# Counting the lower digits of a sort by pairs of half digits, in a graph-network kernel on one Trainium2 core

## Chip, cores and metric

The kernel runs on one core of one Trainium2 chip. The metric is the device time of one execution in microseconds (us), from the first to the last instruction and the little that lies around them; lower is better. PE is TensorE, DVE is VectorE, ACT is ScalarE, POOL is GpSimd and SP is SyncE; PEld is the weight load of TensorE.

## What is computed

Four graph-network layers run over 50,000 nodes of 256 features and 25,000 edges, each followed by a residual and a layer norm. Every layer gathers node rows by one end of the edges and sums them by the other end:

```python
edge_index = jnp.stack([src, dst])
x = _layernorm(x + _L0_gnn_ref(x, edge_index, edge_weight, W_l, b_l, W_r), axis=-1)   # mean over dst
x = _layernorm(x + _L1_gnn_ref(x, edge_index, edge_type_16, ...), axis=-1)            # 16 relations, twice
x = _layernorm(x + _L2_gnn_ref(x, edge_index, W, b), axis=-1)                         # mean over src
x = _layernorm(x + _L3_gnn_ref(x, edge_index, ...), axis=-1)                          # GCN, then attention
# inside each layer
agg = jax.ops.segment_sum(msgs[src], dst, num_segments=n)
```

The kernel therefore needs the edges sorted by `dst` and, as a second list, by `src`. It sorts them itself, before the first layer. This sort, and the preparation ahead of it, is all that the change touches.

## The kernel before

The program is a row of blocks. Inside a block each engine has its own hand-written instruction stream, the streams meet through semaphores, and a block ends when all engines have come to its end.

**First blocks.** A first block makes constants on POOL (`ones`, `ident`, `iota` and others, lines 309 to 326), and then DVE makes six selection columns `sel` (lines 334 to 337). A second block writes a small key from `edge_key` into DRAM: POOL issues eight tiny transfers (line 355) so that the semaphores `scattered` stand at a first count, SP issues thirteen more, and ACT raises some 70 semaphores by one.

**Sort pass "lo".** A node number has 16 bits; the radix sort has two passes of 8 bits. The 25,600 edge slots lie as 128 partitions by T = 200 columns, for LISTS = 2 lists (keyed by `dst` and by `src`). `sort_pass("lo", 0, ...)` does this in order:

1. SP loads the columns, DVE makes records and keys, the lower digits `dig` and the upper digits `dig_upper` (lines 484 to 493).
2. *Counting loop.* For each of 400 columns DVE compares `iota` with the digit and writes a one-hot row of 256 (line 498), and PE multiplies it with a matrix of ones into PSUM (line 592), so that in the end each partition holds how often each of the 256 digits occurs. Slots are handed back and forth with `count_hot_ready` (which is `msg_ready`) and `hot_used` (`product`). One more matmul with zeros closes the sum (line 593).
3. DVE copies the totals (line 508), scans them to start positions `base_lo` (lines 510, 511), and PE puts these into PSUM (line 596).
4. *Rank loop.* For each of 400 columns the one-hot row is made again, PE adds up positions, DVE reads the position off (line 527), ACT turns it into an index (line 568) and POOL scatters 128 records by an indirect DMA (line 635). In the same loop PE counts pairs of upper and lower digit (line 608) for later use.

**Sort pass "hi"** loads what pass "lo" has written and does the rank loop again with the upper digit; the start positions come from the pair counts, so it has no counting loop. Weight preparation is spread over its parts. After it come `prepare_both` and the edge and node passes, each waiting for what the ones before have written to DRAM.

Of the kernel before, what the change touches and what calls it, by code (L numbers as in the profile page):

```python
# [48 lines left out]
def gnn_kernel(nc, A, out):  # L49
# [19 lines left out]
    with ctx:  # L69
# [123 lines left out]
        sel = sb("sel", [P, 6], F32, wt)  # L193

# [109 lines left out]
        with ExitStack() as tmp:  # L304
            block = tmp.enter_context(nc.Block(no_gpsimd_drain=True))

            @block.gpsimd
            def _(pool):
                pool.memset(rel_raw[:, :, :], 0.0).then_inc(pool_step.sem, 1)
                pool.memset(ones[:, :], 1.0)  # L310
                pool.memset(onesb[:, :], 1.0)
                pool.memset(eps_col[:, 0:1], EPS / 4)
                pool.memset(eps_col[:, 1:2], EPS)
                pool.memset(zero_b[:, :], 0.0)
                pool.memset(no_sum[:, :], 0.0)
                pool.memset(b_l0[:, D:DW], 0.0)
                pool.iota(iota[:, :], [[1, D]], base=0, channel_multiplier=0, allow_small_or_imprecise_dtypes=True)
                pool.iota(rel_iota[:, :], [[0, 3], [1, 32]], base=0, channel_multiplier=0, allow_small_or_imprecise_dtypes=True)
                pool.iota(part[:, :], [[0, 1]], base=0, channel_multiplier=1, allow_small_or_imprecise_dtypes=True).then_inc(pool_step.sem, 1)
                pool.wait_ge(pool_step.sem, 2)  # L320
                pool.affine_select(ident[:, :], ones[:, :], [[-1, P]], ALU.is_equal, 0.0, base=0, channel_multiplier=1)
                pool.affine_select(identb[:, :], onesb[:, :], [[-1, P]], ALU.is_equal, 0.0, base=0, channel_multiplier=1)
                pool.affine_select(lower[:, :], ones[:, :], [[1, P]], ALU.is_gt, 0.0, base=0, channel_multiplier=-1)
                pool.affine_select(lowerb[:, :], onesb[:, :], [[1, P]], ALU.is_gt, 0.0, base=0, channel_multiplier=-1)
                pool.affine_select(restb[:, :], onesb[:, :], [[-1, P]], ALU.is_ge, 0.0, base=0, channel_multiplier=1)
                pool.affine_select(upper[:, :], ones[:, :], [[-1, P]], ALU.is_gt, 0.0, base=0, channel_multiplier=1).then_inc(pool_step.sem, 1)
            pool_step.close(3)

            @block.vector
            def _(dve):  # L330
                dve.wait_ge(pool_step.sem, 3)

                for k in range(3):
                    link(dve, dve.tensor_scalar(sel[:, k:k + 1], part[:, :], float(k), None, ALU.is_equal))
                    link(dve, dve.tensor_scalar(sel[:, 3 + k:4 + k], part[:, :], 32.0 * k, None, ALU.is_ge))
                for k in range(2):
                    link(dve, dve.tensor_tensor(sel[:, 3 + k:4 + k], sel[:, 3 + k:4 + k], sel[:, 4 + k:5 + k], ALU.subtract))


# [3 lines left out]
        with ExitStack() as tmp:  # L343
            edge_key = sb("edge_key", [1, 4], F32, tmp)
            block = tmp.enter_context(nc.Block(no_gpsimd_drain=True))

            @block.vector
            def _(dve):
                dve.memset(edge_key[:, :], -1.0).then_inc(ready.sem, 1)

            @block.gpsimd
            def _(pool):
                pool.wait_ge(ready.sem, ready.at(1))
                for k, c in enumerate(primed_dma):
                    pool.dma_start(first_round[k:k + 1, :], edge_key[:, :]).then_inc(c.sem, 16)
                for c in primed_dma:
                    pool.wait_ge(c.sem, 16)
                    c.close(16)
# [7 lines left out]
            @block.sync  # L366
            def _(sp):
                sp.wait_ge(ready.sem, ready.at(1))
                for k, c in enumerate(stored):
                    sp.dma_start(first_round[SLOTS + k:SLOTS + k + 1, :], edge_key[:, :]).then_inc(c.sem, 16)  # L370
                for a in (by_dst, by_src):
                    for r in (0, EP + 1):
                        sp.dma_start(a[r:r + 1, :], edge_key[:, :]).then_inc(cleared.sem, 16)
                for c in stored:
                    sp.wait_ge(c.sem, 16)
                    c.close(16)
                sp.dma_start(seg_s[EP:EP + P, :], no_sum[:, 0:D]).then_inc(cleared.sem, 16)
                sp.wait_ge(cleared.sem, cleared.at(80))
# [10 lines left out]
        def sort_pass(name, digit, targets):  # L389
# [9 lines left out]
            count_hot_ready = msg_ready  # L399
# [7 lines left out]
            with ExitStack() as tmp:  # L407
# [16 lines left out]
                else:  # L424
# [9 lines left out]
                    pn = tmp.enter_context(nc.psum_tensor("pn", [P, LISTS, 512], F32))  # L434
                n_load = 2 * LISTS if digit else 3 * (1 + (RESTE > 0))
                counting = 0 if digit else ROUNDS
# [32 lines left out]
                def _(dve):  # L469
# [44 lines left out]
                    for part_no, (a, b) in enumerate(splits):  # L514
                        with dve.Fori(a, b) as i:
                            for t in range(TURNS):
                                for j in range(LISTS):
                                    k = j * TURNS + t
                                    dve.wait_ge(hot_used[k].sem, hot_used[k].at(i + counting))
# [11 lines left out]
                    if not digit:  # L531
                        dve.wait_ge(pe_step.sem, pe_step.at(2))
# [7 lines left out]
                        dve.wait_ge(pe_step.sem, pe_step.at(3))  # L540
# [34 lines left out]
                def _(pe):  # L575
# [64 lines left out]
                for k in range(SLOTS):  # L640
                    for c in (places_ready, hot_ready, rank_ready, record_ready, to_ready):
                        c[k].close(ROUNDS)
                    hot_used[k].close(counting + ROUNDS)
                    count_hot_ready[k].close(counting)
                    scattered[k].close(16 * ROUNDS)
                pe_step.close(5 if digit else 3)
# [1015 lines left out]
```

## Time and profile before

| | |
|---|---|
| Median of 3 runs | 6621.0 us (6618.45 to 6622.93) |
| The profiled execution's own time | 6627.66 us |
| Its span, first to last instruction | 6625.9 us |
| Busy share of the span | PE 66%, DVE 67%, ACT 40%, POOL 71% |
| Mean granted clock of TensorE | 0.807 of full |

The profiled execution is one of several and lies 6.7 us above the median of the others. The sort stages are the first 1,160 us of the span; shares over the whole span say little of them, so they are read by stretches.

### The profile page before, as it was taken

How to read it: one execution, taken by the hardware profiler on the slowest of the kernel's cores; microseconds unless marked ns; L12 is line 12 of the kernel's file. 1: busy time of each engine (PE TensorE's matmuls, PEld its weight loads, DVE VectorE, ACT ScalarE, POOL GpSimd, SP SyncE). 2: the span in 40 equal slices, each digit the busy share in tenths (PEclk: the TensorE clock that was granted, in tenths of full speed). 3: DMA queues.
4: the chain of work that ended last, by engine and by line, in shares of the span. 5: the costliest groups of instructions: out<-in, count | busy, mean ns of one | idle time of the engine just before them, and what ended most of it. 6: DMA issues, size and time to landing. Idle time of an engine off the chain costs nothing. (4 is left out here: it accounts for less than half of the span.)

```text
span 6625.9 us, 99978 instructions
## 1 busy us (share of the span) xinstructions
PE 4401.3 (66%) x20833; PEld 3167.5 (48%) x20833; DVE 4419.9 (67%) x12139; ACT 2629.0 (40%) x6481; POOL 4711.2 (71%) x4787
## 2 busy tenths in 40 slices
PE   7776544498998988989989989000008880005998
PEld 3222111377786767777767767000007770004666
DVE  8666554777888865559867766455436666666776
ACT  1332222355663223332245555344433332333555
POOL 2776777376777877778877757777677767776664
PEclk9676555799999999999999999555559995557999
DMA  1001000367995458874499966888668884557998
GB/s 20 2 2 12 2 2 8 106 203 258 312 310 166 143 185 304 304 248 143 141 351 394 393 219 199 283 298 305 207 199 299 308 288 142 154 153 272 365 353 292
DMA packets 559149, 1382.32 MB, mean 209 GB/s; under 512 B 162837, under 2 KB 321234, under 8 KB 559042
## 3 DMA queue, kind: packets, MB, share of 16 engines
q1 hardware_dynamic: 296066, 577.08, 26.2%
q0 software_dynamic: 206240, 496.20, 25.6%
q10 hardware_dynamic: 56736, 308.03, 11.4%
q14 instruction: 90, 0.74, 0.0%
q8 instruction: 17, 0.28, 0.0%
HBM read 911.44 MB, written 469.46 MB: 208 GB/s over the span
## 5 line engine op out<-in xcount | busy, mean ns | idle before, releaser
L1143 POOL DMA_INDIRECT in_n<-seg_s,ends_d x1173 | 1146.2, 977 | 375.9 <-issue 347.9
L1199 ACT COPY xT_n<-ps_n 128x512 f32<-128x512 f32 x975 | 509.2, 594 | 1372.9 <-PE ps_n L1160 1372.9
L1143 POOL DMA_INDIRECT in_n<-seg_d,ends_d x782 | 755.4, 966 | 305.7 <-issue 223.9
L1173 PE MATMUL ps_n<-w_g,xT_n 128*128 128x256 f32 x3128 | 763.2, 395 | 54.5 <-DVE u_n L1283 53.8
L1173 PE MATMUL ps_n<-w_root,xT_n 128*128 128x256 f32 x3128 | 762.4, 394 | 49.2 <-DVE u_n L1302 48.6
L1212 ACT ACTIVATE u_n<-u_n,scale_n 128x256 f32<-128x256 f32 (+1 forms) x1552 | 790.6, 595 | 1.5 <-ACT u_n L1212 1.5
L1173 PEld LDWEIGHTS ps_n<-w_g,xT_n 128*128 128x128 f32 x3128 | 585.0, 194 | 184.7 <-issue 96.1
L1173 PEld LDWEIGHTS ps_n<-w_root,xT_n 128*128 128x128 f32 x3128 | 585.0, 194 | 176.4 <-issue 97.7
L1302 DVE TENSOR_TENSOR u_n<-ps_n,in_n 128x512 f32<-128x512 f32 x588 | 402.9, 685 | 383.3 <-DMA in_n<-seg_s,ends_d 237.3
L1160 PE MATMUL ps_n<-ident,in_n 128*128 128x128 f32 x3910 | 487.1, 275 | 87.8 <-DVE in_n L1263 43.5
L635 POOL DMA_INDIRECT sorted_lo<-outrec_lo,to_lo x400 | 386.8, 967 | 222.0 <-ACT to_lo L568 188.5
L1018 PE MATMUL ps_e<-acc_e,carry_d 128*128 128x256 f32 (+1 forms) x8 | 3.3, 499 | 789.5 <-DVE acc_e L936 788.8
L915 DVE TENSOR_TENSOR prod_e<-ps_e,msg_e 128x512 f32<-128x512 f32 x800 | 512.8, 683 | 14.8 <-ACT msg_e L890 7.9
L1160 PEld LDWEIGHTS ps_n<-ident,in_n 128*128 128x128 f32 x3910 | 452.7, 142 | 123.4 <-DVE in_n L1263 44.9
L1325 DVE BATCH_NORM_STATS2 stats_n<-u_n 128x6 f32<-128x512 f32 (+1 forms) x784 | 496.6, 688 | 2.4
L835 POOL DMA_INDIRECT rows_e<-x,gather_d x400 | 381.7, 954 | 142.2 <-issue 81.5
L1143 POOL DMA_INDIRECT in_n<-seg_s,ends_s x391 | 390.4, 999 | 121.3 <-issue 118.8
L890 ACT ACTIVATE msg_e<-rows_e,w_rel 128x256 f32<-128x256 f32 x400 | 203.0, 508 | 536.1 <-DMA rows_e<-y,gather_d 269.0
L1173 PE MATMUL ps_n<-w_wr,xT_n 128*128 128x256 f32 x1564 | 363.5, 390 | 43.7 <-DVE u_n L1302 43.3
L1007 PE MATMUL ps_e<-prod_e,ident 128*128 128x256 f32 x1600 | 380.9, 381 | 0.0
L1018 PEld LDWEIGHTS ps_e<-acc_e,carry_d 128*128 128x128 f32 x8 | 1.4, 218 | 791.1 <-DVE acc_e L936 790.0
L1597 PE MATMUL ps_att<-att_diag,ones 128*128 128x128 f32 x4 | 1.2, 461 | 535.5 <-DVE att_diag L1534 535.5
(370 smaller groups left out, 10156.1 us busy)
## 6 DMA issues: line engine op xcount, KB each, us to landing
in_n<-x SPq DMA_DIRECT2D x195, 768.0 KB
in_n<-x SPq DMA_DIRECT2D x130, 780.0 KB
x<-u_n ACTq DMA_DIRECT2D x130, 768.0 KB
y<-u_n ACTq DMA_DIRECT2D x130, 768.0 KB
in_n<-y SPq DMA_DIRECT2D x130, 768.0 KB
seg_s<-acc_e SPq DMA_DIRECT2D x600, 128.0 KB
seg_d<-res_e SPq DMA_DIRECT2D x400, 130.0 KB, 3.0
x<-u_n ACTq DMA_DIRECT2D x65, 780.0 KB
```

The costliest lines, as they stand in the source:

```text
L635: pool.indirect_dma_start(out=targets[j][:, :], out_offset=bass.IndirectOffsetOnAxis(ap=to[:, k:k + 1], axis=0), in_=out_rec[:, k, :], in_ ...
L835: pool.indirect_dma_start(out=rows[:, k, :], out_offset=None, in_=table[:, :], in_offset=bass.IndirectOffsetOnAxis(ap=o.gather[:, n:n + 1] ...
L890: act.activation(msg[:, k, :], rows[:, k, 0:D], ACT.Copy, scale=w).then_inc(msg_ready[k].sem, 1)
L915: ins = dve.tensor_tensor(prod[:, k % BUFS, h * 512:(h + 1) * 512].rearrange("p (i b o) -> p i b o", i=2, o=4), rel_ps[:, 2 * (k % 2) + h, ...
L1007: ins = pe.matmul(out_ps[:, k % BUFS, :], ident[:, :], src[:, j * D:(j + 1) * D], start=(j == 0), stop=(j == parts - 1))
L1143: pool.indirect_dma_start(out=inp[s][0][0:pp, q, :], out_offset=None, in_=ins[0][0][:, :], in_offset=bass.IndirectOffsetOnAxis(ap=o.ends[0 ...
L1160: last = pe.transpose(turn_ps[:, g, z:z + pp], inp[s][1][0:pp, 2 * g + q, c * P:(c + 1) * P], ident[0:pp, 0:pp])
L1173: last = pe.matmul(out_ps[0:pp, g, q * D:(q + 1) * D], xT[:, s % 2, g, z:z + pp], matrix[:, c, :], start=(bias is None and c == 0), stop=( ...
L1199: last = act.copy(xT[:, s % 2, g, 0:m * D], turn_ps[:, g, 0:m * D])
L1212: last = act.activation(u[s][0:pp, q, 0:D], u[s][0:pp, q, 0:D], ACT.Identity, bias=scale[0:pp, s, q, 1:2], scale=scale[0:pp, s, q, 0:1])
L1302: dve.tensor_tensor(us[0:pp, a:b, :], o_ps, ag[0:pp, a:b, 0:D], ALU.add).then_inc(row_ready[g].sem, 1)
L1325: last = dve.bn_stats(stats[0:pp, s, 6 * g:6 * g + 6], two)
```

## The change

Two things change.

*The counting.* The lower digit is split into two half digits of 4 bits. DVE makes the half digits (two integer operations of 128 x 400 and one cast of 128 x 800), and then four wide comparisons, each of 128 x 200 x 16 elements, write a one-hot row of 16 for each column: list 0 upper half, list 0 lower half, list 1 upper half, list 1 lower half. In each comparison one operand is the half digit repeated 16 times (a step of 0 in the innermost dimension) and the other is `nibble_iota` repeated 200 times. PE takes eight columns at a time: the 128 x 128 block of upper halves is the stationary operand and that of lower halves the moving one, and 25 such matmuls per list are added up. Only the eight 16 x 16 blocks on the diagonal belong to one column with itself. DVE keeps these with `block_mask`, sums the eight blocks (a reduction over a step of 16), and spreads the rows over 16 x 16 with `nibble_mask`; one fp32 matmul with ones per list then gives all partitions the 256 totals. From there on the code is as before.

*The first blocks.* The two blocks become one. POOL makes `no_sum` and `ones`, issues its eight small transfers, makes the other constants and the two new ones, and waits for the transfers at its end. DVE writes `edge_key` first and makes `nibble_mask` and `sel` when POOL has signalled the last constant.

```diff
             @block.gpsimd
             def _(pool):
+                pool.memset(no_sum[:, :], 0.0)
+                pool.memset(ones[:, :], 1.0).then_inc(pool_step.sem, 1)
+                pool.wait_ge(ready.sem, ready.at(1))
+                for k, c in enumerate(primed_dma):
+                    pool.dma_start(first_round[k:k + 1, :], edge_key[:, :]).then_inc(c.sem, 16)
+                pool.memset(rel_raw[:, :, :], 0.0)
...
+                pool.affine_select(upper[:, :], ones[:, :], [[-1, P]], ALU.is_gt, 0.0, base=0, channel_multiplier=1).then_inc(pool_step.sem, 1)
+                for c in primed_dma:
+                    pool.wait_ge(c.sem, 16)
+                    c.close(16)
+            pool_step.close(4)
...
                 dve.memset(edge_key[:, :], -1.0).then_inc(ready.sem, 1)
+                dve.wait_ge(pool_step.sem, 4)
+                link(dve, dve.tensor_reduce(nibble_mask[:, :], ident[:, :].rearrange("p (k a) -> p a k", a=16), AX.X, ALU.add))
...
+                        link(dve, dve.tensor_scalar(nibble_i[:, :, 0, :], dig_i[:, :, :], 4, None, ALU.logical_shift_right))
+                        link(dve, dve.tensor_scalar(nibble_i[:, :, 1, :], dig_i[:, :, :], 15, None, ALU.bitwise_and))
+                        link(dve, dve.tensor_copy(nibble[:, :, :, :], nibble_i[:, :, :, :]))
...
-                        with dve.Fori(0, ROUNDS) as i:
-                            for t, j in ORDER:
-                                k = j * TURNS + t
-                                dve.wait_ge(hot_used[k].sem, hot_used[k].at(i))
-                                one_hot(i, t, j, count_hot_ready)
-                        dve.wait_ge(pe_step.sem, pe_step.at(1))
-                        link(dve, dve.tensor_copy(total[:, :, :], ph[:, 0, 1, :].rearrange("p (j d) -> p j d", j=LISTS)))
+                        for j in range(LISTS):
+                            for h in range(2):
+                                link(dve, dve.tensor_tensor(nibble_hot[:, j, h],
+                                                            nibble[:, j, h, :].rearrange("p (t a) -> p t a", a=1).broadcast_to([P, T, 16]),
+                                                            nibble_iota[:, :].rearrange("p (t a) -> p t a", t=1).broadcast_to([P, T, 16]), ALU.is_equal))
+                            marks["nibbles", j] = chain.base
+                        for j in range(LISTS):
+                            dve.wait_ge(pe_step.sem, pe_step.at(1 + j))
+                            link(dve, dve.tensor_tensor(pairs_count[:, j, :], ph[:, j, 1, 0:P], block_mask[:, :], ALU.mult))
+                            link(dve, dve.tensor_reduce(pairs_sum[:, j, :], pairs_count[:, j, :].rearrange("p (k b) -> p b k", b=16), AX.X, ALU.add))
+                            link(dve, dve.tensor_tensor(pairs_row[:, j], ...))
+                        marks["pairs"] = chain.base
+                        dve.wait_ge(pe_step.sem, pe_step.at(3))
+                        link(dve, dve.tensor_copy(total[:, :, :], ph[:, :, 2, 0:D]))
...
-                        pe.matmul(ph[:, 0, 1, :], identb[:, :], both(zero_b), start=True, stop=False)
-                        with pe.Fori(0, ROUNDS) as i:
-                            for t, j in ORDER:
-                                k = j * TURNS + t
-                                pe.wait_ge(count_hot_ready[k].sem, count_hot_ready[k].at(i + 1))
-                                pe.matmul(ph[:, 0, 1, j * D:(j + 1) * D], onesb[:, :], hot[:, k, :], start=False, stop=False).then_inc(hot_used[k].sem, 1)
-                        pe.matmul(ph[:, 0, 1, :], identb[:, :], both(zero_b), start=False, stop=True).then_inc(pe_step.sem, 1)
+                        for j in range(LISTS):
+                            pe.wait_ge(chain.sem, marks["nibbles", j])
+                            for a in range(0, T, 8):
+                                ins = pe.matmul(ph[:, j, 1, 0:P], nibble_hot[:, j, 0, a:a + 8, :].rearrange("p t a -> p (t a)"),
+                                                nibble_hot[:, j, 1, a:a + 8, :].rearrange("p t a -> p (t a)"), start=(a == 0), stop=(a + 8 == T))
+                            ins.then_inc(pe_step.sem, 1)
+                        pe.wait_ge(chain.sem, marks["pairs"])
+                        for j in range(LISTS):
+                            ins = pe.matmul(ph[:, j, 2, 0:D], ones[:, :], pairs_row[:, j].rearrange("p a b -> p (a b)"), start=True, stop=True)
+                        ins.then_inc(pe_step.sem, 1)
                         pe.wait_ge(chain.sem, marks["base"])
```

On DVE, in pass "lo" of the kernel before, the digits are followed by the counting loop; the body has eight comparisons like the last row here and runs 50 times:

```order
L489 TENSOR_SCALAR digi_lo<-key_lo 128x400
L490 CAST dig_lo<-digi_lo 128x400
L492 TENSOR_SCALAR digi_lo<-key_lo 128x400
L493 CAST dig_upper<-digi_lo 128x400
L502 UNCONDITIONAL_BRANCH
L502 ISA
L498 ISA
L498 TENSOR_SCALAR hot_lo<-iota,dig_lo 128x256
```

The same place on DVE after the change, from the half digits to the copy of the totals:

```order
L496 TENSOR_SCALAR nibble_i<-digi_lo 128x2x200
L497 TENSOR_SCALAR nibble_i<-digi_lo 128x2x200
L498 CAST nibble<-nibble_i 128x800
L499 TENSOR_SCALAR digi_lo<-key_lo 128x400
L500 CAST dig_upper<-digi_lo 128x400
L511 TENSOR_TENSOR nibble_hot<-nibble,nibble_iota 128x3200 x4
L517 TENSOR_TENSOR pairs_count<-ph_lo,block_mask 128x128
L518 TENSOR_REDUCE pairs_sum<-pairs_count 128x16
L519 TENSOR_TENSOR pairs_row<-pairs_sum,nibble_mask 128x256
```

The 400 looped comparisons are gone; three conversions, four wide comparisons and two groups of three small operations (the second, for list 1, follows the rows shown) stand there now.

On PE, at the same place of pass "lo", the kernel before has this, from the clearing of the pair counts to the start positions:

```order
L586 MATMUL pn<-zero_b,identb 128x512 x2
L587 MATMUL ph_lo<-zero_b,identb 128x512
L588 UNCONDITIONAL_BRANCH
L588 ISA
L592 MATMUL ph_lo<-hot_lo,onesb 128x256 x8
L588 REGISTER_ALU
L588 COMPARE_AND_BRANCH
L593 MATMUL ph_lo<-zero_b,identb 128x512
L596 MATMUL ph_lo<-base_lo,ident 128x256 x2
```

After the change PE has this there:

```order
L602 MATMUL pn<-zero_b,identb 128x512 x2
L606 MATMUL ph_lo<-nibble_hot 128x128 x50
L611 MATMUL ph_lo<-pairs_row,ones 128x256 x2
L615 MATMUL ph_lo<-base_lo,ident 128x256 x2
L617 UNCONDITIONAL_BRANCH
```

The loop of 400 matmuls and the two that clear and close it are replaced by 50 matmuls in a straight line and two fp32 ones.

## Rows read from the trace of the kernel before

**Rows 1.** Timeline, first 16 us: start, duration, engine, line, work, idle before it.

```profile
0.83 1.80 POOL L309 MEMSET rel_raw<- 96x2048 f32 x1 [0.29 <-POOLq L1652]
2.57 0.20 POOL L310 MEMSET ones<- 128x128 f32 x1
3.17 0.32 POOL L315 MEMSET no_sum<- 128x260 f32 x1
5.49 0.28 POOL L326 TENSOR_SCALAR_AFFINE_SELECT upper<-ones 128x128 f32<-128x128 f32 x1
6.93 0.35 DVE L337 TENSOR_TENSOR sel<-sel 128x1 f32<-128x1 f32 x2
7.91 0.06 DVE L349 MEMSET edge_key<- 1x4 f32 x1 [0.62 <-PEq L304]
8.35 4.36 POOL L355 DMA_DIRECT2D first_round<-edge_key  x8 [2.58 <-DVEq L343]
15.10 0.23 DVE L472 MEMSET raw<- 128x200 int32 x1 [7.13 <-PEq L343]
```

**Rows 2.** Timeline, from the digits to the first scatter of pass "lo".

```profile
25.88 0.37 DVE L492 TENSOR_SCALAR digi_lo<-key_lo 128x400 int32<-128x400 int32 x1
26.29 0.37 DVE L493 CAST dig_upper<-digi_lo 128x400 f32<-128x400 int32 x1
26.75 25.54 SPq L226 DMA_DIRECT2D rel_raw<-in_L_gnn_W_dram x24
...
27.00 78.54 DVE L498 TENSOR_SCALAR hot_lo<-iota,dig_lo 128x256 bf16<-128x256 bf16 x400 [0.35 <-DVE dig_upper L493]
...
105.82 0.38 PE L593 MATMUL ph_lo<-zero_b,identb 128*128 128x512 bf16 x1
106.24 0.69 DVE L508 COPY total<-ph_lo 128x512 f32<-128x512 f32 x1 [0.70 <-PE ph_lo L593]
...
109.17 2.07 PE L596 MATMUL ph_lo<-base_lo,ident 128*128 128x256 f32 x4 [2.96 <-DVE base_lo L511]
...
113.09 1.06 POOL L635 DMA_INDIRECT sorted_lo<-outrec_lo,to_lo  x1 [100.38 <-ACT to_lo L568]
```

**Rows 3.** Line 635, scatters of both passes: ns min/median/max, first and last start.

```profile
L635 POOL DMA_INDIRECT sorted_lo<-outrec_lo,to_lo x400: 954/958/1744, 113.1 to 619.8; - x134
L635 POOL DMA_INDIRECT by_dst<-outrec_hi,to_hi x200: 954/958/2732, 640.5 to 1151.5; - x100
```

**Rows 4.** Timeline, first operation of the preparation behind both passes.

```profile
1162.07 0.51 DVE L694 TENSOR_TENSOR same_d<-cur_pd,prv_pd 128x200 f32<-128x200 f32 x1 [26.48 <-DMA nxt_pd<-by_dst]
```

**Rows 5.** Timeline of DVE in that preparation, operations like the new ones.

```profile
1164.97 0.36 DVE L704 TENSOR_REDUCE f_pd<-inhead_pd 128x1 f32<-128x200 f32 x1
...
1168.15 0.35 DVE L713 SCALAR_TENSOR_TENSOR carry_d<-ph_pd,cur_pd,lower 128x128 f32<-128x128 f32 x1 [1.40 <-PE ph_pd L767]
...
1194.17 3.70 DVE L731 TENSOR_TENSOR sameC_pd<-inhead_pd,runs_pd 128x3400 f32<-128x3400 f32 x1
...
1214.80 5.86 DVE L738 TENSOR_REDUCE f_pd<-V_pd 128x200 f32<-128x3200 f32 x1
```

**Rows 6.** Groups by line, DVE: a cast to bf16 and a two-operand operation, 2048 wide.

```profile
L274 DVE TENSOR_TENSOR rel_raw<-rel_raw,rel_hi 96x2048 f32<-96x2048 f32 x1 | 2.3, 2290 | 0.0
...
L273 DVE CAST rel_hi<-rel_raw 96x2048 bf16<-96x2048 f32 x1 | 1.2, 1218 | 0.0
```

**Rows 7.** Timeline of PE: bf16 matmuls of 128 columns, each with new weights.

```profile
1542.78 0.33 PE L1184 MATMUL rel_ps<-identb,rel_one 128*96 128x128 bf16 x3
...
2035.13 0.77 PE L1184 MATMUL rel_ps<-identb,rel_one 128*96 128x128 bf16 x5 [7.36 <-ACT rel_hot L1231]
```

**Rows 8.** Windows: us, busy (instructions) of PE, PEld, DVE, ACT, POOL, granted clock, DMA.

```profile
250.00:300.00 50.00, 40.45 (x159) 15.09 (x157) 32.48 (x156) 17.27 (x85) 37.91 (x40) 0.57 0.03 2
850.00:900.00 50.00, 25.77 (x80) 8.10 (x78) 28.76 (x123) 11.46 (x80) 37.81 (x41) 0.50 0.03 2
...
2035.00:2037.00 2.00, 0.77 (x5) 0.55 (x5) 0.32 (x2) 1.74 (x5) 0.00 (x0) 0.50 0.97 393
```

More of the change, by code:

```diff
@@ L302, in weights_on_tensor @@
             ins.then_inc(pe_step.sem, 1)
[L304 to L337, printed above, removed]
         primed_dma = scattered
@@ L345, in gnn_kernel, with _ @@
             block = tmp.enter_context(nc.Block(no_gpsimd_drain=True))
+            @block.gpsimd
+            def _(pool):
+                pool.memset(no_sum[:, :], 0.0)
[4 more added lines that the diff above has]
+                pool.memset(rel_raw[:, :, :], 0.0)
+                pool.memset(onesb[:, :], 1.0)
+                pool.memset(eps_col[:, 0:1], EPS / 4)
+                pool.memset(eps_col[:, 1:2], EPS)
+                pool.memset(zero_b[:, :], 0.0)
+                pool.memset(b_l0[:, D:DW], 0.0)
+                pool.iota(nibble_iota[:, :], [[1, 16]], base=0, channel_multiplier=0, allow_small_or_imprecise_dtypes=True)
+                pool.iota(iota[:, :], [[1, D]], base=0, channel_multiplier=0, allow_small_or_imprecise_dtypes=True)
+                pool.iota(rel_iota[:, :], [[0, 3], [1, 32]], base=0, channel_multiplier=0, allow_small_or_imprecise_dtypes=True)
+                pool.iota(part[:, :], [[0, 1]], base=0, channel_multiplier=1, allow_small_or_imprecise_dtypes=True).then_inc(pool_step.sem, 1)
+                pool.wait_ge(pool_step.sem, 2)
+                pool.affine_select(block_mask[:, :], ones[:, :], [[-16, 8], [0, 16]], ALU.is_ge, 0.0, base=0, channel_multiplier=1).then_inc(pool_step.sem, 1)
+                pool.affine_select(ident[:, :], ones[:, :], [[-1, P]], ALU.is_equal, 0.0, base=0, channel_multiplier=1)
+                pool.affine_select(identb[:, :], onesb[:, :], [[-1, P]], ALU.is_equal, 0.0, base=0, channel_multiplier=1)
+                pool.affine_select(lower[:, :], ones[:, :], [[1, P]], ALU.is_gt, 0.0, base=0, channel_multiplier=-1)
+                pool.affine_select(lowerb[:, :], onesb[:, :], [[1, P]], ALU.is_gt, 0.0, base=0, channel_multiplier=-1)
+                pool.affine_select(restb[:, :], onesb[:, :], [[-1, P]], ALU.is_ge, 0.0, base=0, channel_multiplier=1)
+                pool.wait_ge(pool_step.sem, 3)
+                pool.affine_select(block_mask[:, :], block_mask[:, :], [[16, 8], [0, 16]], ALU.is_ge, 0.0, base=15, channel_multiplier=-1)
+                pool.affine_select(upper[:, :], ones[:, :], [[-1, P]], ALU.is_gt, 0.0, base=0, channel_multiplier=1).then_inc(pool_step.sem, 1)
+                for c in primed_dma:
+                    pool.wait_ge(c.sem, 16)
+                    c.close(16)
@@ L349, in _ @@
                 dve.memset(edge_key[:, :], -1.0).then_inc(ready.sem, 1)
[L351 to L358, printed above, removed]
+                dve.wait_ge(pool_step.sem, 4)
+                link(dve, dve.tensor_reduce(nibble_mask[:, :], ident[:, :].rearrange("p (k a) -> p a k", a=16), AX.X, ALU.add))
+                for k in range(3):
+                    link(dve, dve.tensor_scalar(sel[:, k:k + 1], part[:, :], float(k), None, ALU.is_equal))
+                    link(dve, dve.tensor_scalar(sel[:, 3 + k:4 + k], part[:, :], 32.0 * k, None, ALU.is_ge))
+                for k in range(2):
+                    link(dve, dve.tensor_tensor(sel[:, 3 + k:4 + k], sel[:, 3 + k:4 + k], sel[:, 4 + k:5 + k], ALU.subtract))
             @block.scalar
@@ L434, in sort_pass @@
                     pn = tmp.enter_context(nc.psum_tensor("pn", [P, LISTS, 512], F32))
+                    nibble = sb("nibble", [P, LISTS, 2, T], BF16, tmp)
+                    nibble_i = sb("nibble_i", [P, LISTS, 2, T], I32, tmp)
+                    nibble_hot = sb("nibble_hot", [P, LISTS, 2, T, 16], BF16, tmp)
+                    pairs_count = sb("pairs_count", [P, LISTS, P], F32, tmp)
+                    pairs_sum = sb("pairs_sum", [P, LISTS, 16], F32, tmp)
+                    pairs_row = sb("pairs_row", [P, LISTS, 16, 16], F32, tmp)
+                    assert T % 8 == 0
                 n_load = 2 * LISTS if digit else 3 * (1 + (RESTE > 0))
-                counting = 0 if digit else ROUNDS
                 marks = {}
@@ L518, in _ @@
                                     k = j * TURNS + t
-                                    dve.wait_ge(hot_used[k].sem, hot_used[k].at(i + counting))
+                                    dve.wait_ge(hot_used[k].sem, hot_used[k].at(i))
                                     if not digit:
@@ L642, in sort_pass @@
                         c[k].close(ROUNDS)
-                    hot_used[k].close(counting + ROUNDS)
-                    count_hot_ready[k].close(counting)
+                    hot_used[k].close(ROUNDS)
                     scattered[k].close(16 * ROUNDS)
-                pe_step.close(5 if digit else 3)
+                pe_step.close(5)
         sort_pass("lo", 0, sorted_lo)
```

12 lines of the change are left out of this document (9 added, 3 removed).

## The prediction

> **What bounds the kernel now.** No single engine bounds the whole span, so I read the first 1,160 us stretch by stretch. I began with the timeline of the first 16 us [rows 1]: the two opening blocks follow one another. POOL makes constants until 5.77 us, DVE's `sel` is ready at 7.28, the second block starts at 7.91, POOL's eight small transfers are issued by 12.71, and only at 15.10 does pass "lo" begin on DVE. Next, the timeline up to the first scatter [rows 2]: the digits are ready at 26.66 us (26.29 + 0.37), the counting loop fills DVE from 27.00 to 105.54, PE closes the sum, and DVE copies the totals at 106.24. During these 79.6 us (106.24 - 26.66) nothing else of the program moves on: POOL's first scatter comes at 113.09, after 100.38 us without work. The loop is bound by DVE: 400 comparisons in 78.54 us are 0.196 us each, back to back, without a gap in the row. So the counting loop lies on the path with all of its length.
>
> Behind it I read the line of the scatters [rows 3]. 400 of them start between 113.1 and 619.8 us, 1.270 us apart, of which 0.958 is the scatter itself. That is the pace of the rank loop, and it doesn't depend on when the loop begins. The next stage then waits for what the scatters wrote: the preparation's first DVE operation sat idle 26.48 us, ended by the load of `by_dst` [rows 4]. Work is handed on by data from stage to stage, and I found nothing that waits for a time of its own; a us saved ahead of the rank loop should thus arrive at the end.
>
> **What the change takes away.** The stretch from the digits to the copy of the totals, 79.6 us [rows 2].
>
> **What it puts there instead**, in the order in which DVE and PE must do it.
>
> *Conversions.* Two integer operations of 128x400 and a cast of 128x800. The two of 128x400 in the trace start 0.41 us apart [rows 2]; I take 0.4, 0.4 and 0.6 (between the 0.37 of half the width and twice that), together 1.4 us; bounds 1.2 and 1.6.
>
> *Four wide comparisons.* Each has two operands, 3,200 elements per partition, one of them a repeated value. The nearest row is line 731, where DVE multiplies 3,400 elements, with a value repeated along the innermost dimension, in 3.70 us [rows 5]; 3,200 would be 3.48, with a gap of 0.04 to the next, 3.53, and four 14.1 us. That row is fp32 and the new operation bf16, so both ends are needed. Lower end: a bf16 cast of 2,048 takes 1.22 us where the two-operand fp32 operation of the same width takes 2.29 [rows 6], 0.53 of it; at that rate four are 7.6 us. Upper end: the slowest row of this width, a reduction over strided elements, took 5.86 us for 3,200 [rows 5]; four would be 23.6 us. I take 14.1: line 731 is the only row that has two operands and a repeated value.
>
> *PE, 25 matmuls per list.* Those of list 0 begin after two comparisons, 7 us before DVE is through with list 1, and are hidden there; so are DVE's three small operations for list 0, which run while PE works on list 1 (uncovered they would be 1.3 us). What stands on the path is list 1. Matmuls of 128 columns in bf16 with new weights each are in line 1184: five in 0.77 us after an idle time of 7.36 us, three in 0.33 within dense work [rows 7]. In the window of the first the granted clock is 0.50 [rows 8], that is 1.2 GHz. PE will have stood idle for long here, so I go by the slow row: 25 are at most five times 0.77 = 3.9 us, and since each group carries one drain, I take 3.3 with both hand-overs. Bounds: 3.9, and 1.3, which is 25 x 128 columns at 2.4 GHz.
>
> The Trainium skill (TensorE: Matmul & The Clock Gate, "Back-to-back issue gap") gives about 81 ns per matmul for a sustained stream of weight load and matmul at 128 columns. By it 25 would be 2.0 us, an estimate, and the total 1.3 us lower; the slow row shows 0.15 us per matmul, drain included, and no run here has 25 in a row.
>
> *DVE, three operations for list 1.* A two-operand one of 128 elements from PSUM, 0.35 (line 713); a reduction of 128, 0.36 for 200 in line 704; and one of 256, which line 713 plus 128 elements at line 731's rate puts at 0.48 [rows 5]. With gaps 1.3 us; bounds 0.9 and 1.6.
>
> *Two fp32 matmuls of 256 columns.* Line 596 is the same shape and count: 2.07 us [rows 2], with hand-over 2.1. I keep it as the upper bound too; at the higher clock half of it, 1.1.
>
> Sum: 1.4 + 14.1 + 3.3 + 1.3 + 2.1 = 22.2 us in place of 79.6, **57.4 us less**.
>
> *The first blocks.* POOL starts at 0.83 again, makes `no_sum` and `ones` (0.5 us), and issues the eight transfers in 4.36 [rows 1] as soon as DVE has written the key, so until some 5.7 or 6.0. The other constants took from 0.83 to 5.77 less those 0.5, 4.5 us; the two new masks and the small iota add three operations of at most 0.28 each. POOL ends near 11.0. Then DVE needs a reduction (0.4) and `sel`, which took from 5.77 to 7.28, 1.5 us; with the 0.62 us that the block's end cost before, pass "lo" starts at 13.6 instead of 15.10, **1.5 us less**. The landing of POOL's transfers, which was on the path before, now lies beside the making of constants. Bounds: nothing, and 2.5 us, if the masks cost less and the key comes at once.
>
> Together 58.9 us. The profiled execution lay 6.7 us above the median; its own 6627.66 would become 6568.8, and the median of 6621.0 becomes **6562.1 us**. With all lower bounds the stretch is 12.1 us and the gain 67.5 + 2.5 = 70, a time of 6551; with all upper bounds it is 32.8 us, the gain 46.8, and the time 6574.
>
> **Edits that I cost at nothing.** The rank loop gets the same instructions with smaller counts to wait for. ACT's wait for the digits ends 1.4 us later; its first work is covered by the 80 us that become 22. The loads of weights, which SP issues until 52.3 us [rows 2], now end about when the first scatter starts, near 54 us; they share the DMA engines, but a scatter's slot is needed again only eight scatters, 10 us, later.
>
> **Rivals.**
>
> *The comparisons run at the rate of a bf16 cast.* Then they cost 7.6 us rather than 14.1, and the time is 6555.6. For it: all three tiles are bf16. Against it: one operand repeats each value 16 times, and the only row with such an operand has the full price. Chance 0.06. The Trainium skill (VectorE: DVE Perf Modes, "The perf-mode tier table") puts a two-operand operation on bf16 in SBUF at twice the rate of fp32, which is this rival. Its page Vector Engine (DVE) Microarchitecture Reference, section 5.1, asks that all operands step by one element for it, which a repeated value doesn't; line 731, in fp32, can't show which holds.
>
> *The repeated reads cost as much as the strided reduction.* Comparisons 23.6 us, time 6571.6. For it: line 738 shows that an access pattern can nearly double a price. Against it: line 731 has a repeated operand and no such price. Chance 0.06.
>
> *The rank loop loses its pace* (the other side). The counting loop kept PE busy right up to the rank loop; without it PE could stay at its lower clock, and PE, not POOL, would set the pace. Each 0.1 us per scatter costs 40 us: 1.42 us per scatter would eat up the whole gain, and at 1.45 the time would be 6562 + 400 x 0.18 = 6634, slower. Against it: at a granted clock of 0.57 PE is busy 40.45 of 50 us in the rank loop and POOL still makes its 40 scatters; scaled to 0.50 that is at most 46.1 of 50, which still fits. The "hi" pass ran at 0.50 with 41 scatters [rows 8]. Chance 0.03.
>
> *The gain is taken back by a later wait*, so that the time stays near 6621. It would need a stage bound to something that starts early and ends late, such as the weight loads; they are issued by 52.3 us and the rank loop alone runs on for 500 us. Chance 0.02.
>
> **How the numbers follow.** The forecast has the remaining 0.83, with a range of its own from 6556 to 6568: 4.5 us is the spread of the runs shown, and the rest the PE and block terms. The range from 6551 to 6574 takes in the bounds of the unknown costs and with them both rivals on the comparisons. About 0.2%, 13 us, is what a measurement of this kernel can tell from no change. Faster by more than that are the forecast, both rivals on the comparisons and half of the rank-loop case, whose loss may be small: 0.96; within it 0.02; slower 0.02.
>
> **What would show it.** In the changed kernel's profile: four rows of 128x3200 on DVE of 3.5 us each; two trains of 25 matmuls of about 3 us, the first during the third comparison; the copy of the totals near 47 us; the first scatter near 54 us, and 1.27 us from one to the next; pass "lo" starting on DVE near 13.6 us; and everything behind the rank loop earlier by nearly the same 59 us. It is wrong if the comparisons show another price, if the spacing of the scatters grows, or if a later stage starts less early than the rank loop ends.

## The result and the profile after

| | before | after |
|---|---|---|
| Median | 6619.73 us (4 runs, 6615.49 to 6622.93) | 6562.05 us (4 runs, 6556.15 to 6566.86) |
| Ratio after to before, 95% interval | | 0.9913 (0.9901 to 0.9925) |
| Profiled execution | 6627.66 us | 6556.15 us |

The change makes the kernel 57.7 us faster. Forecast were 6562.1 us and a gain of 58.9; the time lies in the range.

The timeline of the changed kernel's start, to be laid beside [rows 1], has the same columns:

```profile
0.82 0.31 POOL L316 MEMSET no_sum<- 128x260 f32 x1 [0.29 <-POOLq L1670]
0.88 0.06 DVE L348 MEMSET edge_key<- 1x4 f32 x1 [0.88 <-PEq L1670]
...
1.38 4.32 POOL L320 DMA_DIRECT2D first_round<-edge_key  x8
...
10.66 0.28 POOL L340 TENSOR_SCALAR_AFFINE_SELECT upper<-ones 128x128 f32<-128x128 f32 x1
10.98 0.37 DVE L351 TENSOR_REDUCE nibble_mask<-ident 128x16 f32<-128x128 f32 x1 [10.03 <-POOL upper L340]
...
12.50 0.35 DVE L356 TENSOR_TENSOR sel<-sel 128x1 f32<-128x1 f32 x2
...
13.52 0.23 DVE L476 MEMSET raw<- 128x200 int32 x1 [0.66 <-PEq L310]
```

POOL ends at 10.94 (forecast 11.0) and pass "lo" begins at 13.52 (forecast 13.6). What stands last in the block is now the last constant and DVE's work behind it; before, it was the landing of POOL's transfers.

Next the counting stretch of the changed kernel, which answers to [rows 2]:

```profile
25.02 0.58 DVE L498 CAST nibble<-nibble_i 128x800 bf16<-128x800 int32 x1
...
26.04 0.37 DVE L500 CAST dig_upper<-digi_lo 128x400 f32<-128x400 int32 x1
26.44 14.07 DVE L511 TENSOR_TENSOR nibble_hot<-nibble,nibble_iota 128x3200 bf16<-128x3200 bf16 x4
...
33.51 2.85 PE L606 MATMUL ph_lo<-nibble_hot 128*128 128x128 bf16 x25 [19.06 <-DVE nibble_hot L511]
40.54 0.29 DVE L517 TENSOR_TENSOR pairs_count<-ph_lo,block_mask 128x128 f32<-128x128 f32 x1
...
40.56 2.85 PE L606 MATMUL ph_lo<-nibble_hot 128*128 128x128 bf16 x25 [4.20 <-DVE nibble_hot L511]
...
43.52 0.29 DVE L517 TENSOR_TENSOR pairs_count<-ph_lo,block_mask 128x128 f32<-128x128 f32 x1 [1.82 <-PE ph_lo L606]
43.84 0.37 DVE L518 TENSOR_REDUCE pairs_sum<-pairs_count 128x16 f32<-128x128 f32 x1
44.24 0.43 DVE L519 TENSOR_TENSOR pairs_row<-pairs_sum,nibble_mask 128x256 f32<-128x256 f32 x1
...
44.73 2.08 PE L611 MATMUL ph_lo<-pairs_row,ones 128*128 128x256 f32 x4 [1.32 <-DVE pairs_row L519]
46.91 0.69 DVE L524 COPY total<-ph_lo 128x512 f32<-128x512 f32 x1 [2.24 <-PE ph_lo L611]
...
53.66 1.09 POOL L654 DMA_INDIRECT sorted_lo<-outrec_lo,to_lo  x1 [42.72 <-ACT to_lo L584]
```

The first train of PE runs while DVE makes list 1's comparisons, and DVE's first group of small operations runs during the second train: only the second train, the second small group and the two fp32 matmuls lie behind the comparisons. From the last digit operation's end, 26.41, to the copy of the totals are 20.50 us; with the three conversions, which stand ahead of it and take 1.41, it is 21.9 in place of 79.6. The first scatter starts 59.4 us earlier than before.

Line 654 is line 635 of before, the scatters, and line 712 is line 694 [rows 3, 4]; the columns are ns min/median/max, then first and last start:

```profile
L654 POOL DMA_INDIRECT sorted_lo<-outrec_lo,to_lo x400: 954/958/1742, 53.7 to 558.7; - x134
L654 POOL DMA_INDIRECT by_dst<-outrec_hi,to_hi x200: 954/958/2733, 579.9 to 1090.6; - x100
L712 DVE TENSOR_TENSOR same_d<-cur_pd,prv_pd x1: 509/509/509, 1100.7 to 1100.7; 128x200 f32<-128x200 f32 x1
```

The scatters are 505.0 us / 399 = 1.266 us apart (1.270 before), and the preparation begins 61.4 us earlier; of the 2 us beyond 59.4, 1.7 are pass "lo"'s own scatters (506.7 us before). So the sort stages hand on what they saved.

### The profile page after: what moved, and what is told of

Read it like the earlier page. It is cut to its first block and busy times, and to the rows that moved or that the text cites. A ratio compares the mean times of both kernels' runs of the same rounds, so it can differ in the third digit from the quotient of the medians.

```text
span 6554.4 us, 97874 instructions
## 1 busy us (share of the span) xinstructions
PE 4339.9 (66%) x20485; PEld 3144.5 (48%) x20485; DVE 4359.5 (67%) x11753; ACT 2628.3 (40%) x6481; POOL 4694.3 (72%) x4790
## 5 line engine op out<-in xcount | busy, mean ns | idle before, releaser
L654 POOL DMA_INDIRECT sorted_lo<-outrec_lo,to_lo x400 | 385.2, 963 | 164.4 <-ACT to_lo L584 127.8
```

The source lines that it names most:

```text
L654: pool.indirect_dma_start(out=targets[j][:, :], out_offset=bass.IndirectOffsetOnAxis(ap=to[:, k:k + 1], axis=0), in_=out_rec[:, k, :], in_ ...
```

## The experiments

Theory A says that only the stretch ahead of the rank loop and the first blocks became shorter, and that this arrives at the end one for one. The rival, theory B, comes from the two profiled executions, which differ by 71.5 us and not by 59: later passes would gain too. Runs that were timed in rounds share one chip and one set of 15 runs of the kernel before (median 6618.64 us, 6606.05 to 6636.52), except the last.

**The changed kernel again**, unaltered.

> The changed kernel again, unaltered, beside the kernel before on this chip. Theory A (only the stretch ahead of the rank loop and the first blocks got shorter, by 59 us, and this arrives whole at the end): 59 us less than the kernel before, 54 to 64, ratio 0.991. Theory B (the two profiled executions differ by 71.5 us, so some 12 us come from later passes that the change makes shorter too): 71 us less, ratio 0.989. In the profile, theory A expects the conv and attention node passes to differ between executions of the same kernel by as much as they differ between before and after (10 us); theory B expects them again as short as in the first profile of the changed kernel.

Measured: 6560.81 us (5 runs, 6553.06 to 6567.84), ratio 0.9912 (0.9898 to 0.9927), 57.8 us less. This is theory A's number; 71 us would be a ratio of 0.9893, just outside the interval. The 12 us that the first profiles had beyond it lie mainly in the node pass behind the third layer, which loads rows by indirect DMA and uses no PE. A row for the whole of this pass from each of four kernels (us, busy time and instructions of PE, PEld, DVE, ACT and POOL, granted clock, DMA share, GB/s); first the kernel before:

```profile
4151.90:4660.30 508.40, 0.00 (x0) 0.00 (x0) 261.36 (x579) 209.17 (x439) 389.56 (x391) 0.50 0.88 299
```

The changed kernel:

```profile
4087.40:4586.20 498.80, 0.00 (x0) 0.00 (x0) 261.27 (x579) 210.35 (x441) 380.02 (x391) 0.50 0.89 304
```

The changed kernel with its comparisons made five times (below):

```profile
4151.70:4660.10 508.40, 0.00 (x0) 0.00 (x0) 261.07 (x579) 210.33 (x442) 389.61 (x390) 0.50 0.87 299
```

The version with merged first blocks and the old counting (below):

```profile
4150.80:4647.60 496.80, 0.00 (x0) 0.00 (x0) 261.60 (x579) 208.46 (x437) 378.01 (x390) 0.50 0.89 306
```

The pass takes 497 to 499 us at 304 to 306 GB/s or 508 at 299, and both lengths occur with either way of counting, so the counting doesn't decide it. Nor does the chip: the control and the version with five times the comparisons, 498.4 and 508.4 us, ran on one. But what theory A expected of the control's profile didn't come: its pass is as short as in the first profile of the changed kernel, and no one kernel was seen with both lengths; the other versions lie between 497 and 507. That two executions of one kernel can differ, by half as much, shows in another pass, the node pass of the first layer. The rows of the changed kernel in its first profile and in the control:

```profile
1457.50:1957.70 500.20, 456.72 (x2510) 404.48 (x2511) 426.52 (x953) 323.67 (x687) 381.33 (x391) 0.95 0.91 302
1457.60:1962.80 505.20, 459.69 (x2525) 406.90 (x2526) 427.30 (x955) 327.05 (x693) 386.42 (x390) 0.96 0.90 299
```

In all these passes POOL issues 391 loads one behind the other, with 0.31 us between them, and the length goes with the mean time of one load: 999 ns in the pass of 508.4 us, 974 in that of 498.8. Why the loads differ by 2% wasn't tried.

**The comparisons made five times.**

```diff
-                            for h in range(2):
+                            for h in 5 * (0, 1):
```

> Each wide comparison is made five times over instead of once: sixteen more of 3.52 us, 56.3 us more on DVE ahead of the rank loop, and nothing else changed. Theory A (what counts is only how long the stretch ahead of the rank loop is): the copy of the totals at 103 us, scatters still 1.27 us apart, and about the time of the kernel before less 3 us (ratio 0.999 to 1.000). Theory B (the 12 us more in the profiles come with the new kind of counting, through later passes): 15 us below the kernel before, ratio 0.998. A third way: with PE idle for 28 us more ahead of the rank loop, its scatters come slower, and the time is above that of before.

Measured: 6619.62 us (10 runs), ratio 1.000 (0.999 to 1.001). The rows of the timeline are the comparisons and the copy of the totals, and that of the line is the scatters:

```profile
26.55 70.47 DVE L511 TENSOR_TENSOR nibble_hot<-nibble,nibble_iota 128x3200 bf16<-128x3200 bf16 x20
...
103.42 0.69 DVE L524 COPY total<-ph_lo 128x512 f32<-128x512 f32 x1 [2.24 <-PE ph_lo L611]
```

```profile
L654 POOL DMA_INDIRECT sorted_lo<-outrec_lo,to_lo x400: 954/958/1747, 110.2 to 619.9; - x134
```

The 56.4 us come back in full: 59 us above the changed kernel on the same chip, with a spread of either that leaves some 6 us open. Theory B would have been 15 us lower than the kernel before, a ratio of 0.998, outside the interval. The third way falls too, though the rank loop is 509.7 us long, against 504 to 507 elsewhere: POOL's idle time behind the first scatter is 121.7 us in all, as in the changed kernel and, to 0.1, in the one before, and the 4.7 us more than in the changed kernel are in the scatters themselves (389.9 us of busy time against 385.2). POOL did not wait longer for PE, which had been busy for only 7.8 of the 77 us ahead of the loop.

**The first blocks alone, and the counting alone.** The one version has the new counting with the two old first blocks, the other the merged block with the old counting and no masks.

```diff
             def _(pool):
-                pool.memset(no_sum[:, :], 0.0)
-                pool.memset(ones[:, :], 1.0).then_inc(pool_step.sem, 1)
-                pool.wait_ge(ready.sem, ready.at(1))
-                for k, c in enumerate(primed_dma):
-                    pool.dma_start(first_round[k:k + 1, :], edge_key[:, :]).then_inc(c.sem, 16)
-                pool.memset(rel_raw[:, :, :], 0.0)
+                pool.memset(rel_raw[:, :, :], 0.0).then_inc(pool_step.sem, 1)
+                pool.memset(ones[:, :], 1.0)
...
+            block = tmp.enter_context(nc.Block(no_gpsimd_drain=True))
...
+                pool.wait_ge(ready.sem, ready.at(1))
+                for k, c in enumerate(primed_dma):
+                    pool.dma_start(first_round[k:k + 1, :], edge_key[:, :]).then_inc(c.sem, 16)
```

The lines are those of the first version against the changed kernel; the second makes the same move the other way in the kernel before.

> The new counting with the two first blocks as they were, the new constants made in the first. If the working is right, pass lo begins on DVE at 15.1 plus 0.5 for POOL's masks, 0.2 for the small iota and 0.4 for DVE's mask, 16.2 us instead of 13.5, and the time is 2.7 us above the changed kernel; the stretch from the digits to the copy of the totals stays at 20.5 us. If merging the blocks is worth nothing, pass lo begins at 13.5 to 14.2.

> The merged first block with the old counting loop and without the new constants. If the working is right, pass lo begins on DVE at 13.5 less 1.1 to 1.2 us for the masks, the iota and the reduction, 12.4 us; the counting stretch is again 79.6 us, and the time is 2.7 us below the kernel before, which a single time can't tell. If merging is worth nothing, pass lo begins near 15.1 less 0.

Measured, one time each: 6562.09 us for the counting alone, 6612.13 us for the blocks alone, beside 6628.99 for the kernel before on that chip. These times can't resolve 3 us; the rows can. With the old blocks:

```profile
6.50 0.36 DVE L340 TENSOR_REDUCE nibble_mask<-ident 128x16 f32<-128x128 f32 x1 [6.50 <-POOL upper L333]
...
16.29 0.23 DVE L485 MEMSET raw<- 128x200 int32 x1 [7.24 <-PEq L351]
```

With the merged block and without masks:

```profile
12.44 0.23 DVE L463 MEMSET raw<- 128x200 int32 x1 [0.67 <-PEq L307]
```

So merging alone is worth 2.7 us (15.10 to 12.44) and the new constants cost 1.1 of that back (13.52); both parts are as the expectations had them.

**The cover taken away.** PE starts list 0 only after all four comparisons.

```diff
-                            pe.wait_ge(chain.sem, marks["nibbles", j])
+                            pe.wait_ge(chain.sem, marks["nibbles", LISTS - 1])
```

> PE starts with list 0 only when DVE has made the comparisons of both lists, so that the first train of 25 matmuls loses its cover. If the cover is what the working says, the second train ends 2.9 us later and the copy of the totals comes 2.9 us later behind the digits (23.5 us instead of 20.5 behind the last digit operation); DVE's small operations for list 0 stay covered by the second train. If the second train had waited for something else anyway, nothing moves. The single time can't tell 3 us.

Measured (one time, 6563.29 us), rows of PE and the copy:

```profile
40.53 5.51 PE L606 MATMUL ph_lo<-nibble_hot 128*128 128x128 bf16 x50 [26.08 <-DVE nibble_hot L511]
...
47.37 1.13 PE L611 MATMUL ph_lo<-pairs_row,ones 128*128 128x256 f32 x4 [1.32 <-DVE pairs_row L519]
48.60 0.69 DVE L524 COPY total<-ph_lo 128x512 f32<-128x512 f32 x1 [1.29 <-PE ph_lo L611]
```

The copy comes 22.2 us behind the digits, 1.7 later and not 2.9. The second train does end 2.6 us later (46.04 against 43.41), but then the two fp32 matmuls take 1.13 us instead of 2.08: PE had no idle time between the trains, and comes out of them faster. The cover is worth less than its length, because what it leaves behind is a PE that stood idle. Yet the second train itself is hardly faster for following at once: the 50 matmuls take 5.51 us, 0.11 us each from the first to the last.

**PE kept busy between the trains**, by nine matmuls of zeros into a free bank.

```diff
+                            for _ in range(9 * j):
+                                pe.matmul(ph[:, 1, 0, :], identb[:, :], both(zero_b), start=True, stop=True)
                             pe.wait_ge(chain.sem, marks["nibbles", j])
```

> The changed kernel with nine matmuls of zeros (512 columns each, into a bank that is not in use) on PE between the two trains, so that PE does not stand idle for 4 us before list 1. Theory A (the trains and the fp32 matmuls are paced by TensorE's lower level after an idle time): the second train takes 1.4 to 1.7 us instead of 2.85 and the two fp32 matmuls 1.1 instead of 2.08, the copy of the totals comes 2.2 us earlier behind the digits (18.3 us instead of 20.5). Theory B (the train is paced by its weight loads, 0.103 us each, at either level): the second train stays at 2.6 to 2.9 us and only the fp32 matmuls gain, 1 us in all. A single time can't tell either.

Measured (one time, 6554.39 us), PE's rows and the copy:

```profile
33.51 2.85 PE L608 MATMUL ph_lo<-nibble_hot 128*128 128x128 bf16 x25 [19.05 <-DVE nibble_hot L511]
36.16 2.29 PE L605 MATMUL ph_lo<-zero_b,identb 128*128 128x512 bf16 x9
40.57 1.57 PE L608 MATMUL ph_lo<-nibble_hot 128*128 128x128 bf16 x25 [2.12 <-DVE nibble_hot L511]
43.45 1.13 PE L613 MATMUL ph_lo<-pairs_row,ones 128*128 128x256 f32 x4 [1.32 <-DVE pairs_row L519]
...
44.69 0.69 DVE L524 COPY total<-ph_lo 128x512 f32<-128x512 f32 x1 [1.29 <-PE ph_lo L613]
```

The same 25 matmuls take 1.57 us in place of 2.85, and the copy comes 18.3 us behind the digits. 25 x 128 columns in 2.85 us is 1.1 columns per ns, which fits the level of 1.2 GHz and not 2.4; in 1.57 us it is 2.0, which only the upper level allows. Theory B, a pace set by the weight loads, falls. The trains of the changed kernel thus run at the lower level, and the zeros in the gap, 2.29 us of dense work, lift the second. The 4 us of idle time ahead of it aren't the whole reason: in the version without cover the second train follows the first with no gap and stays at 0.11 us per matmul, and in the unit-step version below it comes 0.87 us behind the first and takes 2.85 us. What work ahead of a train is enough wasn't tried.

**Unit steps.** The one-hot rows are laid out in groups of eight columns, with the value outside and the column inside, so that no operand repeats a value in its innermost dimension; the masks follow.

```diff
-                                                            nibble[:, j, h, :].rearrange("p (t a) -> p t a", a=1).broadcast_to([P, T, 16]),
+                                                            nibble[:, j, h, :].rearrange("p (g a t) -> p g a t", a=1, t=8).broadcast_to([P, T // 8, 16, 8]),
```

> The wide comparisons are laid out in groups of 8 columns with the half-digit value outside and the column inside, so that both operands and the result have a step of one in the innermost dimension; the masks follow (one of POOL's two mask operations fewer, one DVE reduction more). Theory A (a repeated value in the innermost dimension is what holds the comparison at one element per cycle): each comparison 1.8 to 1.9 us instead of 3.49, the four 7.4 instead of 14.1; the copy of the totals 6.6 us earlier behind the digits; 6555 us where the changed kernel has 6562, 65 us less than before. Theory B (a two-operand comparison on bf16 runs at 3.49 us whatever the step): the same as the changed kernel, 59 us less than before.

Measured: 6547.23 us (5 runs, 6544.66 to 6566.20), ratio 0.9899 (0.9881 to 0.9916). Rows of the comparisons, PE's second train and the copy:

```profile
26.57 7.40 DVE L509 TENSOR_TENSOR nibble_hot<-nibble,nibble_iota 128x3200 bf16<-128x3200 bf16 x4
...
34.04 2.85 PE L605 MATMUL ph_lo<-nibble_hot 128*128 128x128 bf16 x25 [0.87 <-DVE nibble_hot L509]
...
40.30 0.69 DVE L523 COPY total<-ph_lo 128x512 f32<-128x512 f32 x1 [2.23 <-PE ph_lo L610]
```

One comparison takes 1.83 us instead of 3.49, same elements and types, and the copy comes 13.8 us behind the digits, 6.7 earlier. The repeated value in the innermost dimension was the price. The median lies 13.6 us below the control's, which agrees with 6.7 us and more, but the two intervals overlap; the rows carry the verdict.

**Unit steps, and the constants moved into pass "lo"**, made there by POOL while DVE waits for the edge columns; DVE's masks and `sel` go with them. The first block keeps `no_sum`, `ones`, the small transfers and `rel_raw`.

```diff
-                pool.memset(rel_raw[:, :, :], 0.0)
-                pool.memset(onesb[:, :], 1.0)
...
-                pool.affine_select(upper[:, :], ones[:, :], [[-1, P]], ALU.is_gt, 0.0, base=0, channel_multiplier=1).then_inc(pool_step.sem, 1)
+                pool.memset(rel_raw[:, :, :], 0.0).then_inc(pool_step.sem, 1)
...
-                dve.wait_ge(pool_step.sem, 4)
...
+                        dve.wait_ge(pool_step.sem, pool_step.at(2))
...
                 def _(pool):
+                    if not digit:
+                        pool.memset(onesb[:, :], 1.0)
...
+                        pool.affine_select(upper[:, :], ones[:, :], [[-1, P]], ALU.is_gt, 0.0, base=0, channel_multiplier=1).then_inc(pool_step.sem, 1)
```

> As the unit-step version, and the constants that only pass lo and later stages need are made by POOL inside pass lo, with DVE's masks and selection columns beside the wait for the edge columns. Theory A (the end of the first block hangs on the last constant and the DVE work behind it): pass lo begins on DVE near 8.3 us instead of 13.5, the wait for the columns covers the moved work, and the time is 5 us below the unit-step version: 6550 where that has 6555, 70 us less than before. Theory B (the eight small transfers or SP's transfers end the first block nearly as late, or the constants come too late for DVE in pass lo): 0 to 2 us below the unit-step version.

Measured: 6547.08 us (4 runs, 6540.65 to 6551.64), ratio 0.9889 (0.9873 to 0.9905). Rows of DVE:

```profile
8.18 0.23 DVE L450 MEMSET raw<- 128x200 int32 x1 [7.24 <-PEq L310]
...
11.23 0.29 DVE L455 TENSOR_REDUCE nibble_mask<-ident 128x16 f32<-128x128 f32 x1 [1.71 <-POOL upper L649]
...
14.67 1.11 DVE L471 CAST rec_lo<-raw 128x200 f32<-128x200 int32 x3 [1.22 <-DMA raw<-in_edge_type_dram]
...
35.00 0.69 DVE L508 COPY total<-ph_lo 128x512 f32<-128x512 f32 x1 [2.24 <-PE ph_lo L596]
```

Pass "lo" begins at 8.18, DVE still waits 1.22 us for the columns behind the moved work, and the copy of the totals comes 5.3 us earlier than with unit steps alone. Theory A holds by the rows; by the times it is undecided, since 6547.08 stands beside 6547.23.

**All of it, with PE kept busy ahead of both trains** by eight matmuls of zeros each.

> The version with unit steps and moved constants, with eight matmuls of zeros ahead of each train. Theory A of the run before: second train and fp32 matmuls together 2.2 us shorter, the copy of the totals near 32.8 us instead of 35.0, time 2 us below that version, which its spread of 11 us can't tell. Theory B: 1 us shorter. If the zeros come late, they delay the second train and the copy comes later than 35.0.

Measured: 6545.53 us (4 runs, 6532.24 to 6552.78), ratio 0.9896 (0.9880 to 0.9913) against the kernel before on another chip (median 6619.68). PE's rows and the copy:

```profile
24.88 1.57 PE L595 MATMUL ph_lo<-nibble_hot 128*128 128x128 bf16 x25 [0.48 <-DVE nibble_hot L494]
...
28.59 1.57 PE L595 MATMUL ph_lo<-nibble_hot 128*128 128x128 bf16 x25 [0.42 <-DVE nibble_hot L494]
...
31.40 1.13 PE L600 MATMUL ph_lo<-pairs_row,ones 128*128 128x256 f32 x4 [1.24 <-DVE pairs_row L503]
32.64 0.69 DVE L508 COPY total<-ph_lo 128x512 f32<-128x512 f32 x1 [1.29 <-PE ph_lo L600]
```

The copy of the totals comes at 32.64 us, 2.4 earlier, 2.2 of it behind the digits, and both trains take 1.57 us. In the profiles this version's first scatter starts at 39.4 us, against 53.7 in the changed kernel and 113.1 before. That the three last versions beat the kernel before is measured; their medians lie 14 to 17 us below the changed kernel's, and their intervals overlap with its own.

## Why the prediction came out right, and where it did not

- *The stretch lies on the path with all its length.* Shown from both sides: 59.3 us less ahead of the rank loop (57.7 of counting and 1.6 of first blocks) gave 57.7 us, with an interval from 50 to 66, and 56.4 us put back took them away.
- *The time, 6562.1 us.* That 6562.05 meets it to a tenth is luck: the gain came out 1.2 us short, and the median of the kernel before, with a fourth run, 1.3 us below the 6621.0 from which the forecast was worked out.
- *Comparisons, 14.1 us.* Measured 14.07 for the four, by the price of line 731 [rows 5]. That row couldn't show the reason: line 727 of the kernel before, fp32 of the same width with no repeated value, takes 3.70 us as well. The rival at half the price asked the right question, and the unit-step version answers it: it is the repeated value that keeps the half price off. The Trainium skill (VectorE: DVE Perf Modes, "The perf-mode tier table") has a two-operand operation on bf16 in SBUF at twice the rate of fp32; the unit-step version agrees, at 1.83 us. The Trainium skill (Vector Engine (DVE) Microarchitecture Reference, section 5.1) asks for a step of one in every operand; the trace of the changed kernel, at 3.49 us with a step of 0, agrees.
- *PE's second train, 3.3 us with hand-overs.* Measured 3.0 (40.51 to 43.52). Line 1184's slow row was the right one to go by. That the train ran at the lower level is shown by the zeros; that long idle time is the reason is only half of it, as the trains 0.87 us apart and those without a gap show. The Trainium skill's figure for a stream of pairs (TensorE: Matmul & The Clock Gate, "Back-to-back issue gap"), 81 ns, is met by neither kind of train: 25 would be 2.0 us by it, an estimate, against 2.85 in the changed kernel and 1.57 behind the zeros.
- *Small operations, 1.3, and fp32 matmuls, 2.1.* Measured 1.2 (43.52 to 44.73) and 2.2 (44.73 to 46.91). The bound of 1.1 for these matmuls at the higher clock is seen in three of the versions, at 1.13.
- *First blocks, 1.5 us.* Measured 1.58: 2.66 from merging less 1.08 for the new constants.
- *Rank loop keeps its pace.* 1.266 us after, and still 0.30 us of idle time ahead of a scatter when PE had done little for 77 us.
- *Missed: that the profiled execution would become 6568.8 us.* It came out at 6556.15. The step that failed is the spread: 4.5 us over three runs was taken for what executions differ by. Fifteen runs of the kernel before spread over 30 us, and a single node pass differed by 5 us between two executions of the changed kernel. The forecast's own range, 6556 to 6568, was too narrow for a single execution: the nine runs of the changed kernel, the control's counted, go from 6553.06 to 6567.84.
- *Hidden: PE's first train and DVE's first small group.* Both ran under other work, as forecast. What the cover is worth stood not in the prediction but in the expectation of its run, 2.9 us; taking it away cost 1.7, because PE then ran the fp32 matmuls at the upper level.

## What to carry to other kernels

A one-hot count over 256 values by 400 narrow comparisons and matmuls can be made by a few wide comparisons over half digits and a block-diagonal matmul; what it saves is the stretch in which everything else waits. Before pricing a wide two-operand operation on bf16, look at the innermost dimension of each operand: putting the repeated one a dimension further out halved its time here. And before comparing two profiles to the microsecond, find a stage that the change can't touch and see how far it differs between them.

## What the runs showed of the hardware

- The same 25 matmuls of 128 columns took 2.85 us after 4 us of idle time on PE, 2.85 us also 0.87 us behind another such train, and 1.57 us behind eight or nine dense matmuls of 512 columns; the two fp32 matmuls took 2.08 us behind trains with a gap and 1.13 behind 50 matmuls without one or behind the zeros. The window rows read a granted clock of 1.00 in all these stretches, as the one here for PE's first train and the one for the fp32 matmuls of the changed kernel, so at this place of the program the column didn't tell the levels apart and the durations did:

```profile
33.50:36.40 2.90, 2.85 (x25) 2.59 (x25) 2.90 (x1) 0.00 (x0) 0.00 (x0) 1.00 0.98 15
...
44.70:46.80 2.10, 2.07 (x4) 1.18 (x4) 0.00 (x0) 0.00 (x0) 0.00 (x0) 1.00 1.08 17
```

- A node pass in which POOL issues one indirect load behind the other ran at 299 GB/s in some profiles and at 304 to 306 in others, 2% of its time, with the same 391 loads; two executions of one kernel differed by 5 us in another such pass. The cause stays open.
